# Summing the source values in fp32 in place of float32r halves, in a graph network kernel

**Profile.** How to read it: one execution, slowest core, us unless ns; L and a number is a source line. 1 busy time by engine, 2 the same in 40 slices (tenths; PEclk the granted TensorE clock), 3 DMA queues, 4 the chain that set the end, 5 groups by cost and what they waited for, 6 DMA issues and landing times.

```text
span 8744.8 us, 265110 instructions
## 1 busy us (share of the span) xinstructions
PE 8123.1 (93%) x66305; PEld 7515.9 (86%) x66305; DVE 6312.6 (72%) x15508; ACT 5781.2 (66%) x21874; POOL 6502.3 (74%) x6384
## 2 busy tenths in 40 slices
PE   8999999999999899999999999989999999999998
PEld 6888888888888688888888888869888888888888
DVE  6777777777777577777777777757777777777775
ACT  6666666666666566666666666656666666666665
POOL 5777777777777477777777777757777777777775
PEclk8999999999999799999999999979999999999998
DMA  1111111111111111111111111111111111111111
GB/s 38 23 23 23 23 23 23 23 23 23 23 23 23 18 23 23 23 23 23 23 23 23 23 23 23 23 18 23 23 23 23 23 23 23 23 23 23 23 23 18
DMA packets 989840, 199.85 MB, mean 23 GB/s; under 512 B 746042, under 2 KB 988667, under 8 KB 989670
## 3 DMA queue, kind: packets, MB, share of 16 engines
q1 hardware_dynamic: 785798, 146.72, 8.7%
q0 software_dynamic: 204000, 52.63, 8.2%
HBM read 195.15 MB, written 3.52 MB: 23 GB/s over the span
## 4 chain that ended last, share of the span: by engine, by line
POOL 36%; PE 31%; issue 25%; DMA 4%; DVE 2%; DVEq 1%; POOLq 1%; ACT 0%; ACTq 0%
POOL h_src L430 36%; PE ps_p L539 17%; PE ps_g L498 8%; DMA h_src<-h_table,src_s 4%; PE ps_g L518 1%; PE ps_g L506 1%; PE ps_g L507 1%; PE ps_g L501 1%; DVEq L912 1%; DVE picked L873 1%; PE ps_p L594 1%; PE ps_p L607 1%; POOLq L446 0%; DVE h_parts L894 0%; DVE bn_parts L985 0%
## 5 line engine op out<-in xcount | busy, mean ns | idle before, releaser
L430 POOL DMA_INDIRECT h_src<-h_table,src_s x6375 | 6500.8, 1020 | 2175.6 <-issue 1901.6
L539 PE MATMUL ps_p<-h_split,pick_hots 125*128 125x320 f32 x30000 | 5014.6, 318 | 513.5 <-DVE picked L873 503.8
L539 PEld LDWEIGHTS ps_p<-h_split,pick_hots 125*128 125x128 f32 x30000 | 4426.9, 189 | 768.4 <-DVE picked L873 598.2
L498 PEld LDWEIGHTS ps_g<-onehot,prods 128*128 128x128 f32 x18750 | 2308.1, 192 | 70.6 <-issue 57.5
L498 PE MATMUL ps_g<-onehot,prods 128*128 128x48 f32 x18750 | 2314.5, 271 | 19.5 <-issue 10.8
L658 ACT ACTIVATE onehot<-iota,dst_rel 128x48 fp32r<-128x48 f32 x9375 | 2295.9, 320 | 0.0
L613 ACT ACTIVATE g_feat<-ps_g 128x48 f32<-128x48 f32 x1875 | 387.4, 207 | 2658.5 <-PE ps_g L501 2653.8
L894 DVE CAST h_parts<-h_src 128x80 fp32r<-128x80 f32 x1875 | 426.2, 227 | 1939.3 <-DMA h_src<-h_table,src_s 1587.5
L642 ACT ACTIVATE pick_hots<-code_s,rowpart_neg 125x128 fp32r<-125x128 f16 x5625 | 1763.4, 389 | 75.6 <-issue 75.6
L873 DVE SCALAR_TENSOR_TENSOR picked<-iota,rest,ps_p 128x320 f32<-128x320 f32 x3000 | 1611.1, 537 | 241.1 <-PE ps_p L539 210.0
L819 DVE TENSOR_TENSOR prods<-attr_s,h_src 128x640 f32<-128x640 f32 x1875 | 1522.1, 812 | 0.0
(11 more groups left out here) (77 smaller groups left out, 953.4 us busy)
## 6 DMA issues: line engine op xcount, KB each, us to landing
h_src<-h_table,src_s POOLq DMA_INDIRECT x6375
code_s<-code_table SPq DMA_DIRECT2D x1125, 62.5 KB
attr_s<-in_edge_attr SPq DMA_DIRECT2D x1875, 20.0 KB
src_s<-in_src SPq DMA_DIRECT2D x1875, 2.5 KB, 1.6
code_s<-code_table SPq DMA_DIRECT2D x750, 31.2 KB
h_table<-h_rows SPq DMA_DIRECT2D x3, 781.2 KB
prods<-in_dst SPq DMA_DIRECT2D x1, 1562.5 KB, 6.4
x_rows<-in_x SPq DMA_DIRECT2D x1, 781.2 KB
```

The lines of the kernel that those rows point to most:

```text
L430: pool.indirect_dma_start(out=h_src[j][:, t, :], out_offset=None, in_=h_table, in_offset=bass.IndirectOffsetOnAxis(ap=src_s[q][:, t:t + 1] ...
L498: mm(feat, z[:, t, :, :].rearrange("p f i -> p (f i)"), hot[:, t, :].bitcast(F32), start=(t == 0), stop=(t == TILES - 1))
L539: last = mm(ps_p[:, bank, 0:PART * D], pick_hot[j][:, k, m, :], h_split[:, h, m, :], start=(m == 0 and h == 0), stop=(m == PARTS - 1 and h ...
```

**Old kernel.**

| | before |
|---|---|
| time, median of 3 runs | 8737.32 us |
| the profiled execution's span | 8744.8 us |
| TensorE busy | 8123.1 us (93%) |
| GpSimd busy | 6502.3 us (74%) |
| DVE busy | 6312.6 us (72%) |
| ScalarE busy | 5781.2 us (66%) |
| DMA queues, share of 16 engines | 8.7% and 8.2% |

**Task.**

```python
W = (edge_attr @ ew + eb).reshape(edge_attr.shape[0], x.shape[1], rw.shape[1])
xj = x[src]
msg = jnp.einsum('ei,eio->eo', xj, W)
agg = jax.ops.segment_sum(msg, dst, num_segments=x.shape[0])
return agg + x @ rw + rb
```

**Change tried.** The bias sum takes `h_src` in fp32 with a window of one-hot columns in fp32, instead of the two float32r halves. The copy and the subtraction are gone, with them the buffer `h_parts` and the semaphore `s_high`. `g_bias` and `w_bias` have 16 partitions in place of 32. `h_src` is now read by the matmuls, so what overwrites it (the gathers and the sums of picked rows) waits for them (`s_g`), where the gathers waited for the forming (`s_form`) before.

```diff
@@ semaphores and tiles
-        h_parts = [sb(f"h_parts{j}", [P, TILES, 2, D], F32R) for j in range(SLOTS)]
...
-        onehot = [sb(f"onehot{j}", [P, TILES, WINDOW], F32R) for j in range(SLOTS)]
+        onehot = [sb(f"onehot{j}", [P, TILES, WINDOW]) for j in range(SLOTS)]
...
-        g_bias = [sb(f"g_bias{j}", [2 * D, WINDOW]) for j in range(SLOTS)]
+        g_bias = [sb(f"g_bias{j}", [D, WINDOW]) for j in range(SLOTS)]
@@ gpsimd, before the gathers of a slot
-                            pool.wait_ge(s_form, (r - 1) * SLOTS + j + 1 + done)
+                            pool.wait_ge(s_g, (r - 1) * SLOTS + j + 1 + done)
@@ tensor
                 for t in range(TILES):
-                    mm(feat, z[:, t, :, :].rearrange("p f i -> p (f i)"), hot[:, t, :].bitcast(F32),
+                    mm(feat, z[:, t, :, :].rearrange("p f i -> p (f i)"), hot[:, t, :],
                        start=(t == 0), stop=(t == TILES - 1))
                 for t in range(TILES):
-                    last = mm(bias, h[:, t, :, :].rearrange("p s i -> p (s i)"), hot[:, t, :],
+                    last = mm(bias, h[:, t, :], hot[:, t, :],
                               start=(t == 0), stop=(t == TILES - 1))
...
-                    reduce_chunk(ps_g[:, j, G_FEAT], ps_g[0:2 * D, j, G_BIAS],
-                                 h_parts[j], prod[j], onehot[j]).then_inc(s_g, 1)
+                    reduce_chunk(ps_g[:, j, G_FEAT], ps_g[0:D, j, G_BIAS],
+                                 h_src[j], prod[j], onehot[j]).then_inc(s_g, 1)
@@ scalar
-                    copy(g_bias[j][:], ps_g[0:2 * D, j, G_BIAS]).then_inc(s_gcopy, 1)
+                    copy(g_bias[j][:], ps_g[0:D, j, G_BIAS]).then_inc(s_gcopy, 1)
@@ vector
-            def lower_part(j):
-                return v.tensor_tensor(h_parts[j][:, :, 1, :], h_src[j][:], h_parts[j][:, :, 0, :], ALU.subtract)
...
-                def picked_step(r, j):
+                def picked_step(r, j, first):
+                    if not (first and layer == 0):
+                        dve.wait_ge(s_g, r * SLOTS + j - SLOTS + 1 + done)
...
-                    v.tensor_copy(h_parts[j][:, :, 0, :], h_src[j][:]).then_inc(s_high, 1)
...
-                    products(j)
-                    dve.wait_ge(s_high, c + 1 + done)
-                    lower_part(j).then_inc(s_form, 1)
+                    products(j).then_inc(s_form, 1)
```

More of the change, by code:

```diff
@@ L101, in gnn @@
         w_feat = sb("w_feat", [FD, LAYERS, D])
-        w_bias = sb("w_bias", [2 * D, LAYERS, D])
+        w_bias = sb("w_bias", [D, LAYERS, D])
         w_root = sb("w_root", [D, LAYERS, D])
@@ L166, in gnn @@
         wide_feat = sb("wide_feat", [FD, WIDE])
-        wide_bias = sb("wide_bias", [2 * D, WIDE])
+        wide_bias = sb("wide_bias", [D, WIDE])
         ps_g = ctx.enter_context(nc.psum_tensor("ps_g", [P, SLOTS, 512], F32))
@@ L206, in gnn @@
         s_form = sem("s_form")
-        s_high = sem("s_high")
         s_dist = sem("s_dist")
@@ L223, in gnn @@
                                                 sem("w_copy"), sem("w_agg"))
-        w_go_pool, w_iota, w_high, w_add = sem("w_go_pool"), sem("w_iota"), sem("w_high"), sem("w_add")
+        w_go_pool, w_iota, w_add = sem("w_go_pool"), sem("w_iota"), sem("w_add")
         s_start = sem("s_start")
@@ L334, in _ @@
                 (w_bias[0:D], edge_b.rearrange("l (i o) -> i l o", o=D)),
-                (w_bias[D:2 * D], edge_b.rearrange("l (i o) -> i l o", o=D)),
                 (w_root[:], root_w.rearrange("l i o -> i l o")),
@@ L491, in _ @@
             last.then_inc(s_ends_b, 1)
-            pe.wait_ge(s_weights, 9 * 16)
+            pe.wait_ge(s_weights, 8 * 16)
             def reduce_chunk(feat, bias, h, z, hot):
                 for t in range(TILES):
-                    mm(feat, z[:, t, :, :].rearrange("p f i -> p (f i)"), hot[:, t, :].bitcast(F32),
+                    mm(feat, z[:, t, :, :].rearrange("p f i -> p (f i)"), hot[:, t, :],
                        start=(t == 0), stop=(t == TILES - 1))
                 for t in range(TILES):
-                    last = mm(bias, h[:, t, :, :].rearrange("p s i -> p (s i)"), hot[:, t, :],
+                    last = mm(bias, h[:, t, :], hot[:, t, :],
                               start=(t == 0), stop=(t == TILES - 1))
@@ L578, in chunk @@
                     taken(pe, w_form, 2)
-                    reduce_chunk(ps_g[:, 0, :], ps_g[0:2 * D, 1, :], h_parts[0], prod[0], wide_hot).then_inc(w_g, 1)
+                    reduce_chunk(ps_g[:, 0, :], ps_g[0:D, 1, :], h_src[0], prod[0], wide_hot.bitcast(F32)).then_inc(w_g, 1)
                     taken(pe, w_copy, 2)
@@ L619, in _ @@
                      ps_n[0:D, k % 2, 0:NB].rearrange("q (j p) -> q j p", p=ROWS)).then_inc(s_turned, 1)
-            act.wait_ge(s_weights, 9 * 16)
+            act.wait_ge(s_weights, 8 * 16)
             for layer in range(LAYERS):
@@ L701, in chunk @@
                     copy(wide_feat[:], ps_g[:, 0, :]).then_inc(w_copy, 1)
-                    copy(wide_bias[:], ps_g[0:2 * D, 1, :]).then_inc(w_copy, 1)
+                    copy(wide_bias[:], ps_g[0:D, 1, :]).then_inc(w_copy, 1)
                 further_windows(act, mybir.EngineType.Activation, Body(lambda w: None, chunk))
@@ L884, in picked_step, with form_step @@
                             .then_inc(s_picked, 1)
-                def upper_step(r, j, first):
+                def form_step(r, j, first):
                     c = r * SLOTS + j
@@ L893, in upper_step @@
                     dve.wait_ge(s_picked, (r + layer * ROUNDS) * UNITS + FIRST_UNIT[j] + PICKS[j])
-                    v.tensor_copy(h_parts[j][:, :, 0, :], h_src[j][:]).then_inc(s_high, 1)
-                def form_step(r, j, first):
-                    c = r * SLOTS + j
                     dve.wait_ge(s_attr[j], (r + 1 + layer * ROUNDS) * 16)
-                    products(j)
-                    dve.wait_ge(s_high, c + 1 + done)
-                    lower_part(j).then_inc(s_form, 1)
+                    products(j).then_inc(s_form, 1)
                 def add_step(r, j, first, base):
@@ L922, in step @@
                         mask_step(*then, first and j + 1 < SLOTS, range(1))
-                    upper_step(r, j, first)
                     form_step(r, j, first)
@@ L934, in step @@
                     if then:
-                        picked_step(*then)
+                        picked_step(*then, first and j + 1 < SLOTS)
                 dve.wait_ge(s_code_steps, 6)
@@ L940, in _ @@
                 mask_step(0, 0, True, range(PICKS[0]))
-                picked_step(0, 0)
+                picked_step(0, 0, True)
                 rounds(dve, step)
@@ L961, in chunk @@
                     taken(dve, w_rows, 1)
[L962 to L965, removed]
+                    products(0).then_inc(w_form, 1)
                     base = nc.values_load(base_i[0:1, bass.ds(c, 1)], engines=(DVE,), min_val=0,
```

**Predicted.** The prediction took TensorE to become the limit: 8123 us busy, 620 us for the fp32 records and 118 us of other idle time gave 8861 us; 40 us for remaining waits made it 8900 us, range 8790 to 9090.

**Outcome.** Run time went up by 1.8%.

The kernel after the change takes 8891.33 us (median of 4 runs, 8864.64 to 8899.54) against 8732.43 us before in the same runs: ratio 1.0176, 95% interval [1.0156, 1.0195]. It is slower, by 1.8%. The profiled execution has a span of 8888.3 us, 143.5 us more than before.

The account below looks back on a forecast made before the run.

Parts of the forecast that it names:

- TensorE becomes the limit: On TensorE, the fp32 bias matmuls add 1.65 us a round against 1.3 us of slack, so TensorE paces the kernel.
- 1.3 us of slack a round: TensorE's idle time in the loop, mainly waiting for picked rows: 504 us in all over 375 rounds.
- The price of the fp32 sum: Bias matmuls on TensorE: ten fp32 records take about 0.5 us, 0.33 us more per chunk, 620 us over 1875 chunks.
- The record step: Bias matmuls on TensorE: each fp32 record starts 0.05 us behind the one before, read from the small w_feat pair.
- the alternative of 0.12 us a record: Bias matmuls on TensorE: if fp32 records took 0.12 us instead, the kernel would take over 9500 us.
- the forecast's own sum: TensorE's total: 8123 us busy, 620 us for fp32 and 118 us of other idle time, 8861 us.
- 118 us of other idle time: The part of TensorE's 622 idle us outside its waits for picked rows, counted into its total.
- 40 us for remaining waits: Added to TensorE's total for waits that stay where two nearly equal paces meet.
- The relief of DVE by a copy and a subtraction: On DVE, 857 us less work; shortens the step from arriving gather to next mask by some 0.35 us where waited for.
- The strongest way to a faster kernel: Gathers speed up, picked-row waits vanish, fp32 records overlap neighbours: about 8700 us; a faster kernel was given 0.06.
- The new wait of the gathers for the matmuls: On GpSimd, replaces the wait for the forming; looks back a whole round and should cost nothing.

**Why the prediction was right or wrong.**

The main cause of the measured slowdown (8891 against 8732 us) is that GpSimd's gathers, which pace most rounds before and after, last longer: 1038 ns in the mean instead of 1020, 114 of the span's 143.5 us, and their idle time holds the other 31. They last longer because more of them begin while DVE runs a `TENSOR_TENSOR` with two operands in SBUF, and end only some 0.82 us after it. Three runs show that TensorE's longer work is not itself what costs the time. With the copy and the subtraction taken away and the matmuls left in float32r (the bias term then left out of the output) the kernel took 8962 us, with gathers of 1054 ns. With nothing changed but two DVE operations divided into five each, the kernel before took 9577 us, with gathers of 1150 ns. And with the same division, which there let nearly all gathers go before the last of the five ended its hold, the kernel after the change took 8575 us with all its fp32 matmuls, with gathers of 985 ns.

The time was forecast as 8900 us and came out at 8891, but that closeness is luck, as the reason given was wrong where it mattered.

- "TensorE becomes the limit": this step failed. It had been argued that TensorE had 1.3 us of slack a round, from its 504 us of waits for picked rows, and that the fp32 records need 1.65 us. They need 1.4, and the slack was larger. Where TensorE is saturated in the trace after, a round takes 21.95 us, fp32 records and all; less five times 0.27 us that is an estimated 20.6 us for the kernel before, whose rounds took 22.3 us, a slack of some 1.7 us. An engine's busy time counts matmuls that drain in its pauses, so 93% busy was not 93% used. TensorE does set the pace in part of the kernel after (from 3170 to 3820 us it has no idle time), and it is 97% busy and has 68% of the chain that ended last; but outside of that part it stands idle for about 0.5 us a round, and DVE waits 1610 us in all for gathered rows. Where TensorE really is the limit, with the long DVE operations divided, that wait is gone and the time is 8575 us, 316 us less (measured on another occasion, on which the kernel before took 8782 us and not 8732).
- The price of the fp32 sum was forecast as 0.33 us a chunk, 620 us in all. It measured 0.27 us from start to start, 0.51 ms, and TensorE was busier by 491 us. The record step was near (0.043 us in a row of ten, 0.05 forecast), and the alternative of 0.12 us a record did not occur. With this price the forecast's own sum (8123 us busy, 118 us of other idle time) would have been some 8755 us, or 8795 with its 40 us for remaining waits. Nothing in the sum stood for longer gathers.
- The relief of DVE by a copy and a subtraction was to shorten a path and help a little. It has the other sign. Alone, it cost 220 us; the one-hot operation behind it (`pick_hots`) then starts where more gathers begin under it. It stretched them by 104 us over the whole execution before, by 339 us with the relief alone, and by 314 us after the change.
- The strongest way to a faster kernel had been that gathers speed up with less DVE work beside them. Their speed does hang on DVE, which was the right thing to look at; but on the moments at which its operations run, not on their amount.
- The new wait of the gathers for the matmuls was to cost nothing. With it alone the kernel took 8739.9 us, ratio 0.9997. Right; taken out of the change it even made the kernel slower, 8945 us.
- The fp32 matmuls alone gave 8848 us, 106 us more. They too reach the time through the gathers: busy 97 us longer, idle 4 us longer. With the DVE work gone, going over to fp32 added nothing (8962 us in float32r, 8945 us in fp32).

What stays open: the parts do not add up (106 and 220 us alone, 202 together, 159 with the waits as well), and which meeting of gather and operation each part brings about can be read from a trace but was not derived. That the shift in time is what raised the stretch is a reading of the counts; no run moved an operation by a chosen time and left all else alone. Nor is it shown how much of the stretch in the kernel after is cause and how much takes the place of a wait for TensorE, as it does where TensorE is the limit: there it is 0.7 us a round, in the kernel after 1.6 us. And why divided operations let gathers go in one kernel and held them in the other is not known.

**What to carry to other kernels.**

Before taking work off an engine that isn't the limit, look at which instructions of the pacing engine it meets: if one engine's instruction stretches another's, the start times matter more than the amounts, and a removal can cost. To find the pacing engine ask whose results the others stand idle for, and whether that wait goes away in a variant; neither the highest busy share nor an unchanged idle time tells it, as a stretched instruction can hide a wait. A part of the trace where an engine is truly saturated tells what it alone would need. The price of an instruction is read from start to start across its neighbours, as modelled ends overlap. Cutting a blocking operation into pieces is nothing to count on: the same cut brought one kernel to 8575 and the other to 9577 us, where the kernel before took 8782. Fewer two-operand DVE operations on SBUF beside such gathers would be the way to try; no run here did.

**What the runs showed of the hardware.**

- An indirect gather takes 0.94 us on GpSimd, but if a DVE `TENSOR_TENSOR` with two SBUF inputs is running about 0.1 us after the gather's start, it can end 0.81 to 0.84 us after that operation instead: 1.72 us in all in the case shown above. A gather that began up to 0.08 us ahead of the one-hot operation was mostly held by it (68 of 75 in the kernel after), one that began 0.11 us or more ahead never (0 of 333), in between either. The products held 1 of the 425 gathers that began ahead of them. Masks that read PSUM and reductions with one input held none in the kernel before (they ran 0.1 us after the start of some 1730 and 960 gathers).
- Short operations in an unbroken row hold a gather until the last of them ends, or let it go earlier: with the two long operations divided into five, a gather took 1.45 us under five products of 1.08 us together and the subtraction behind them in the kernel before, and 1.07 us under five products of 1.09 us in the kernel after. The row of the divided one-hot operation held 802 of 822 gathers to its end in the first kernel, 95 of 1179 in the second.
- GpSimd's idle time stayed at 0.30 us before a gather even where TensorE set the pace; the gathers lasted 985 ns in the mean instead of waiting.
- The records of fp32 matmuls with 128 rows, 16 columns of weights and 48 moving columns start 0.043 us apart, two for each matmul; those of float32r ones with 32 columns of weights 0.03 us, one for each. Five of the first in place of five of the second cost TensorE 0.27 us.
- TensorE's mean granted clock was 0.980 before, 0.979 after, and 0.951 and 0.923 in the two slowest kernels. Why it fell there was not looked for; DVE waited for gathered rows 1858 and 1488 us in these two, so it is not what paces them.
